# Query norms of a decoder layer: one scalar per head instead of a spread factor, in two steps of VectorE

## The chip, the cores and the metric

The kernel runs on one core of a Trainium2 chip. The metric is the device time of one execution in microseconds, the median of several runs. Before the change it is 2815.64 us, the median of three runs (2812.94 to 2818.02).

The engines are named as the profile names them: PE multiplies matrices (PEld loads its weights), DVE is VectorE, ACT is ScalarE, POOL is GpSimd and SP issues transfers. Each engine works off its own list of instructions in order, and waits on semaphores that the others raise.

## The reference, cut to what matters

One decoder layer in fp32: self attention, then attention of 256 queries per batch element (4 elements) to 1601 context rows and the 256 rows themselves, then a router. The change lies in the second attention. Its queries are projected to 32 heads of 128, each query head is divided by its root mean square, and 4 query heads share a key head (8 key heads):

```
def rms_norm(x, w):
    var = jnp.mean(jnp.square(x.astype(jnp.float32)), axis=-1, keepdims=True)
    return (x.astype(jnp.float32) * jax.lax.rsqrt(var + EPS)).astype(x.dtype) * w
...
q = rms_norm(q, q_norm_w)
k = rms_norm(k, k_norm_w)
qg = q.reshape(bsz, KV_HEADS, groups, q_len, HEAD_DIM)
scale = 1.0 / np.sqrt(HEAD_DIM)
scores = jnp.einsum('bhgqd,bhkd->bhgqk', qg, k) * scale
probs = jax.nn.softmax(scores.astype(jnp.float32), axis=-1).astype(q.dtype)
```

The weights w of both norms and the scale are applied elsewhere. What the changed lines compute is the product of each query row with its factor, one number per row and head.

## The kernel before, in words

The work is cut into 32 *units*, one key head of one batch element each, numbered v, and each unit into 30 *steps*, written s. All engines run through the same steps in one Python loop per engine, and a written schedule (`fill`) says which job stands in which step. The position c of a step in its unit is (s + 20) mod 30. The keys of a unit are projected from 20 steps ahead of their first use on, so two or three units are in flight at once.

In every step the attention itself moves on by one tile of 128 keys against 512 columns (2 of the unit's 4 query heads by 256 queries: a pass of 15 tiles, two passes to a unit): PE writes the scores of a tile to S_ps (`scores`, of which there are two banks), ACT copies them to SBUF times the key's factor (L1309), DVE folds them into the running maximum (`raise_max`, L1652), and 18 steps later, when the maximum of the pass is known, DVE shifts the tile (`shift`, L1636), ACT takes the exponential (L1323, and for some tiles L1322 a rounded copy P_hi), POOL forms the remainder P_lo = P - P_hi (L888) for these tiles and adds the tile to the row sums acc (L906), and PE multiplies with the values (`pv`). PE may write scores s only after the maximum has taken scores s - 2, since S_ps has two banks. Tiles without P_hi are multiplied in full fp32 (L1001) and cost POOL only the addition.

The queries of a unit come in two halves of 128 rows, t = 0 and 1, each with all 4 heads. At c = 1 and 3 (t = 0) and at c = 7 and 9 (t = 1) PE projects them into a bank K_ps; ACT squares them, DVE sums the squares and copies the rows to the SBUF tile natq[t] (`sum_squares`, L1667), ACT and POOL make the eight factors rq (one column for each t and head; POOL's last step is L930, tile rq). Then DVE multiplies natq by rq (`normalise`, L1675), in the step 4 behind c = 9, that is c = 13. At c = 15 PE transposes the first two heads of both t (job QT, `turn_queries`, L1111), for which it waits until both are done:

```
e.wait_ge(s_nat, 2 * v + 2)
```

and at c = 27 the other two heads. PE takes its jobs in order: while it waits there, nothing behind it starts.

In a step DVE does, in this order: `shift`, `raise_max`, sums of squares, the drains of PE's results (among them the y addition, L1753), the values' low parts, `normalise`, the reciprocal's work, and smaller parts that are spread over the run (later self attention, the router).

Of the kernel before, what the change touches and what calls it, by code (L numbers as in the profile page):

```python
# [20 lines left out]
ALU = mybir.AluOpType  # L21
ACT = mybir.ActivationFunctionType
AX = mybir.AxisListType
P = 128
# [21 lines left out]
def layer(nc, x_in, sWq, sbq, sWk, sbk, sWv, sbv, ctx_in, Wq, Wk, Wv, Wo, qw, kw, x1, y_out, Wr, rb, eb, final):  # L46
    B, L, E = ctx_in.shape
    S = x1.shape[1]
    HD = P
    KVH = Wk.shape[1] // HD  # L50
    GR = Wq.shape[1] // HD // KVH
    C = E // P
    TPB = S // P
# [96 lines left out]
    def fill(s):  # L150
        if s < CYCLE_0:
            return OPENING.get(s, [])
        v, c = divmod(s + AHEAD, CYCLE)
        b, h = divmod(v, KVH)
        jobs = []
        if c % 2 == 0:
            jobs.append(("KV", v, c // 2))
        jobs += {
            0: [("KT", v - 1, 3)] if v > 1 else [],
            1: [("Q", v, 0, 0)],  # L160
            3: [("Q", v, 0, 1)],
            5: [("X", b + 1, turn(2 * h)), ("MT", 2 * v - 2)],
            7: [("Q", v, 1, 0)],
            9: [("Q", v, 1, 1)],
            10: [("AT", 2 * v - 3)],
            12: [("RT", 2 * v - 3)],
            11: [("O", 2 * v - 4, 0)],
            13: [("O", 2 * v - 4, 1)],
            15: [("QT", v, 0)],
            17: [("KT", v, 0)],  # L170
            19: [("KT", v, 1)],
            20: [("MT", 2 * v - 1)],
            21: [("O", 2 * v - 3, 0)],
            23: [("O", 2 * v - 3, 1)],
            25: [("AT", 2 * v - 2), ("KT", v, 2)],
            27: [("RT", 2 * v - 2), ("QT", v, 1)],
            29: [("X", b + 1, turn(2 * h + 1))],
        }.get(c, [])

        jobs += ROUTE_PE.get(s, [])  # L180

        def real(job):
            if job[0] == "X":
                return job[1] < B and job[2] < NJ
            if job[0] in ("FR", "FT", "FL", "FW", "FM"):
                return True
            return 0 <= job[1] < (HALVES if job[0] in ("RT", "O", "MT", "AT") else UNITS)
        return [x for x in jobs if real(x)]


    def divided(s):
        return [x[1] for x in fill(s - 6) if x[0] == "RT"]
# [63 lines left out]
    K_AT = {x: n for n, x in enumerate(K_ITEMS)}  # L256
# [19 lines left out]
    def squared(s):  # L276
        return [x for at, x in SQUARED if at == s]

    def rooted(s):
        return [x for at, x in ROOTED if at == s]  # L280


    def pairs(s):
        return [(x[1], x[2] // 2) for x in fill(s) if x[0] == "KV" and (x[2] % 2 or x[2] == NJ - 1)]
# [29 lines left out]
    with ExitStack() as ctx:  # L314
        def sb(name, shape, dt=F32):
            return ctx.enter_context(nc.sbuf_tensor(name, shape, dt))
# [4 lines left out]
        def sem(name):  # L321
            return ctx.enter_context(nc.semaphore(name))
# [27 lines left out]
        natq = [sb(f"natq{i}", [P, GR, HD]) for i in range(TPB)]  # L350
# [61 lines left out]
        rq = sb("rq", [P, 8])  # L412
# [118 lines left out]
        s_kr = sem("K_bank_free")  # L531
# [8 lines left out]
        s_nat = sem("queries_normed")  # L540
# [957 lines left out]
        def _(e):  # L1498
# [114 lines left out]
            def opening_self(part, t, i):  # L1613
                if part == "products":
                    self_products(t)
                elif part == "qk sum":
                    self_qk_sum(t, i)
                elif part == "max":
                    self_max(t)
                elif part == "normalise":  # L1620
                    self_normalise(t)
                elif part == "pv sum":
                    self_pv_sum(t, i)
                elif part == "residual":
                    self_residual(t)
                elif part == "layernorm":
                    self_layernorm(t)

            def shift(t):
                p, j = divmod(t, NJ)  # L1630
                r = rows_of(j)
                if j == 0:
                    e.wait_ge(s_mb, p + 1)
                e.wait_ge(s_cp, t + 1)
                d = row[t % RING][0:r, :]
                e.tensor_tensor(d, d, Mb_ps[0:r, :], ALU.add).then_inc(s_d, 1)  # L1636

            def raise_max(s):
                p, j = divmod(s, NJ)
                v, half = divmod(p, 2)  # L1640
                r = rows_of(j)
                a = top[0:r, :]
                e.wait_ge(s_cp, s + 1)
                src, k = S_ps[s % 2][0:r, :], rk[0:r, v % 2, j:j + 1]
                if j == 0:
                    if p:

                        e.wait_ge(s_ff, F_AT["MT", p - 1] + 1)
                    e.tensor_scalar(a, src, k, None, ALU.mult).then_inc(s_top, 1)
                    return  # L1650
                e.wait_ge(s_top, s)
                e.scalar_tensor_tensor(a, src, k, a, ALU.mult, ALU.max).then_inc(s_top, 1)  # L1652

            def sum_squares(what):
                no = SQ_AT[what]
                e.wait_ge(s_sq, no + 1)
                if what[0] == "K":
                    _, v, g = what
                    k = len(GROUPS[g])
                    e.reduce_sum(ss_k[:, v % 2, 4 * g:4 * g + k], sq[:, 0:k, :], AX.X).then_inc(s_ss, 1)  # L1660
                else:
                    _, v, t = what
                    e.reduce_sum(ss_q[:, 4 * t:4 * t + 4], sq[:], AX.X).then_inc(s_ss, 1)
                    if v:

                        e.wait_ge(s_ff, F_AT["QT", v - 1, 1] + 1)
                    e.tensor_copy(natq[t][:].rearrange("p h d -> p (h d)"), K_ps[K_AT["Q", v, t] % 2][:])\  # L1667
                        .then_inc(s_kr, 1)

            def normalise(v):  # L1670
                e.wait_ge(s_nw, 5 * RT_AT["q", v] + 5)
                e.wait_ge(s_kr, K_AT["Q", v, 1] + 1)
                for t in range(TPB):
                    factor = rq[:, 4 * t:4 * t + 4].unsqueeze(2).to_broadcast([P, GR, HD])
                    e.tensor_tensor(natq[t][:], natq[t][:], factor, ALU.mult).then_inc(s_nat, 1)  # L1675

            def low_values(v, q):
                js = range(2 * q, min(2 * q + 2, NJ))
# [129 lines left out]
            def divide(p):  # L1808
                e.wait_ge(s_rb, 16 * (p + 1))
                e.wait_ge(s_ot, p + 1)  # L1810
                e.tensor_tensor(OT_n[:], OT_n[:], rb_all[:], ALU.mult).then_inc(s_dv, 1)

            def OT_low(p):
                e.wait_ge(s_oh, p + 1)
                e.tensor_tensor(OT_lo[:].rearrange("p g q -> p (g q)"), OT_n[:],
                                f(OT_hi[:]).rearrange("p g q -> p (g q)"), ALU.subtract).then_inc(s_ol, 1)

            for s in STEPS:
                for part, t, i in SELF_AT[s]:
                    opening_self(part, t, i)  # L1820
                if 0 <= s - WAIT < NS:
                    shift(s - WAIT)
                if 0 <= s - 1 < NS:
                    raise_max(s - 1)
                for what in squared(s - 1):
                    sum_squares(what)
                for x in fill(s - 1):
                    if x[0] not in ("KV", "Q"):
                        drain(x)
                for v, q in pairs(s - 1):  # L1830
                    low_values(v, q)
                for kind, v in rooted(s - 4):
                    if kind == "q":
                        normalise(v)
                for p in divided(s - 2):
                    OT_low(p)
                for p in divided(s):
                    divide(p)
                for part, t, i in LATER[s]:
                    later(part, t, i)  # L1840
                for part, b in ROUTE[s]:
                    if part == "stats":
                        x2_stats(b, 2 * b)
                    elif part == "apply":
                        x2_apply(b, 2 * b)
                    elif part == "shift":
                        router_shift(b)
                    elif part == "softmax":
                        router_softmax(b)
                    elif part == "top":  # L1850
                        router_top(b)
                    elif part == "final stats":
                        x2_stats(b, 2 * b + 1)
                    elif part == "final apply":
                        x2_apply(b, 2 * b + 1)
# [32 lines left out]
```

## Time and profile before

| | |
|---|---|
| median of three runs | 2815.64 us (2812.94 to 2818.02) |
| the profiled execution | 2816.99 us, of which 2815.2 us are its span |
| PE busy | 2720.3 us (97%), mean granted clock 0.986 of full speed |
| POOL busy | 2377.3 us (84%) |
| DVE busy | 2221.7 us (79%) in 3596 instructions |
| ACT busy | 2029.4 us (72%) |
| natq times rq, L1675 | 64 instructions, 99.6 us |

The span is the time from the first to the last instruction of the profiled execution. A group's idle time is the time its engine waited just before it. A duration in the trace runs from the start of an instruction to its end and holds the time in which it was started but could not go on; two instructions of DVE in a row overlap a little in the records.

### The profile page before, as it was taken

How to read it: one execution, taken by the hardware profiler on the slowest of the kernel's cores; microseconds unless marked ns; L12 is line 12 of the kernel's file. 1: busy time of each engine (PE TensorE's matmuls, PEld its weight loads, DVE VectorE, ACT ScalarE, POOL GpSimd, SP SyncE). 2: the span in 40 equal slices, each digit the busy share in tenths (PEclk: the TensorE clock that was granted, in tenths of full speed). 3: DMA queues.
4: the chain of work that ended last, by engine and by line, in shares of the span. 5: the costliest groups of instructions: out<-in, count | busy, mean ns of one | idle time of the engine just before them, and what ended most of it. 6: DMA issues, size and time to landing. Idle time of an engine off the chain costs nothing.

```text
span 2815.2 us, 47816 instructions
## 1 busy us (share of the span) xinstructions
PE 2720.3 (97%) x14812; PEld 2220.4 (79%) x14812; DVE 2221.7 (79%) x3596; ACT 2029.4 (72%) x3945; POOL 2377.3 (84%) x2320
## 2 busy tenths in 40 slices
PE   7899999999999999999999999999999999999974
PEld 5777878777878888888888888888888888888853
DVE  5577888888778878888778887787778888788873
ACT  3577777777767777777777777777777777777771
POOL 4399999898888888878889988888898888888893
PEclk9999999999999999999999999999999999999996
DMA  6756565565555454555545455554455445344310
GB/s 234 253 184 216 193 221 193 195 213 184 183 178 200 160 177 169 182 177 196 178 147 193 167 189 174 179 184 165 156 173 173 154 158 180 124 165 150 117 42 26
DMA packets 159434, 485.64 MB, mean 173 GB/s; under 512 B 16839, under 2 KB 27849, under 8 KB 159182
## 3 DMA queue, kind: packets, MB, share of 16 engines
q1 hardware_dynamic: 157592, 481.01, 50.5%
q8 instruction: 121, 1.98, 0.3%
q10 hardware_dynamic: 1590, 1.58, 0.2%
q14 instruction: 131, 1.07, 0.1%
HBM read 403.09 MB, written 79.43 MB: 171 GB/s over the span
## 4 chain that ended last, share of the span: by engine, by line
PE 79%; POOL 9%; issue 6%; DVE 4%; ACT 2%; DMA 1%; SPq 0%; POOLq 0%; ACTq 0%; DVEq 0%
PE K_ps L971 9%; PE K_ps L973 9%; PE K_ps L972 9%; PE OT_ps L1001 7%; PE S_ps L971 6%; PE S_ps L973 6%; PE S_ps L972 6%; POOL acc L906 5%; PE OT_ps L971 5%; PE OT_ps L972 4%; PE OT_ps L973 4%; POOL P_lo L888 2%; PE F_ps L971 2%; PE F_ps L972 2%; PE F_ps L973 2%
## 5 line engine op out<-in xcount | busy, mean ns | idle before, releaser
L906 POOL TENSOR_TENSOR acc<-acc,scores 128x512 f32<-128x512 f32 (+1 forms) x832 | 1120.8, 1347 | 40.4 <-ACT scores L1323 10.1
L888 POOL TENSOR_TENSOR P_lo<-scores,P_hi 128x512 fp32r<-128x512 f32 x672 | 898.4, 1337 | 211.3 <-ACT scores L1323 210.3
L1652 DVE SCALAR_TENSOR_TENSOR running_max<-S_ps,rk,running_max 128x512 f32<-128x512 f32 (+1 forms) x896 | 669.0, 747 | 250.2 <-ACT scores L1309 247.8
L1636 DVE TENSOR_TENSOR scores<-scores,Mb_ps 128x512 f32<-128x512 f32 (+1 forms) x960 | 648.7, 676 | 134.4 <-PE Mb_ps L1127 134.3
L1309 ACT ACTIVATE scores<-S_ps,rk 128x512 f32<-128x512 f32 (+1 forms) x960 | 651.6, 679 | 139.8 <-PE S_ps L973 120.1
L1323 ACT ACTIVATE scores<-scores 128x512 f32<-128x512 f32 (+1 forms) x960 | 596.9, 622 | 59.2 <-DVE scores L1636 57.1
L1322 ACT ACTIVATE P_hi<-scores 128x512 fp32r<-128x512 f32 x672 | 423.1, 630 | 293.7 <-DVE scores L1636 213.9
L971 PE MATMUL S_ps<-QT_hi,KT_hi 128*128 128x512 f32 (+1 forms) x960 | 496.9, 518 | 14.8 <-DVE running_max L1652 13.0
L971 PE MATMUL K_ps<-Wkv_hi,kvT 128*128 128x256 f32 (+1 forms) x1664 | 470.9, 283 | 2.4 <-DVE kvT L1709 2.4
L973 PE MATMUL K_ps<-Wkv_hi,kvT 128*128 128x256 f32 (+1 forms) x1664 | 471.1, 283 | 0.0
L972 PE MATMUL K_ps<-Wkv_lo,kvT 128*128 128x256 f32 (+1 forms) x1664 | 470.3, 283 | 0.0
L973 PE MATMUL S_ps<-QT_hi,KT_lo 128*128 128x512 f32 (+1 forms) x960 | 380.6, 396 | 0.0
L972 PE MATMUL S_ps<-QT_lo,KT_hi 128*128 128x512 f32 (+1 forms) x960 | 379.3, 395 | 0.0
L971 PEld LDWEIGHTS K_ps<-Wkv_hi,kvT 128*128 128x128 f32 (+1 forms) x1664 | 310.3, 186 | 22.4 <-DVE kvT L1709 2.8
L972 PEld LDWEIGHTS K_ps<-Wkv_lo,kvT 128*128 128x128 f32 (+1 forms) x1664 | 310.3, 186 | 20.1
L971 PE MATMUL OT_ps<-P_hi,V_hi 128*128 128x512 f32 x672 | 290.3, 432 | 31.0 <-POOL P_lo L888 30.8
L973 PEld LDWEIGHTS K_ps<-Wkv_hi,kvT 128*128 128x128 f32 (+1 forms) x1664 | 310.7, 187 | 0.0
L1001 PE MATMUL OT_ps<-scores,V_full 128*128 128x512 f32 (+1 forms) x576 | 296.7, 597 | 0.0
L971 PEld LDWEIGHTS S_ps<-QT_hi,KT_hi 128*128 128x128 f32 (+1 forms) x960 | 178.1, 186 | 119.3 <-DVE running_max L1652 46.5
L972 PE MATMUL OT_ps<-P_lo,V_hi 128*128 128x512 f32 x672 | 266.6, 397 | 0.0
L973 PE MATMUL OT_ps<-P_hi,V_lo 128*128 128x512 f32 x672 | 266.0, 396 | 0.0
L972 PEld LDWEIGHTS S_ps<-QT_lo,KT_hi 128*128 128x128 f32 (+1 forms) x960 | 178.9, 186 | 92.4 <-issue 64.1
(226 smaller groups left out, 4666.8 us busy)
## 6 DMA issues: line engine op xcount, KB each, us to landing
kvT<-kvT_scratch SPq DMA_DIRECT2D x403, 512.0 KB, 3.7
Wq_hi<-weight_halves_scratch SPq DMA_DIRECT2D x48, 512.0 KB, 5.4
Wq_lo<-weight_halves_scratch SPq DMA_DIRECT2D x48, 512.0 KB, 6.6
Wo_hi<-weight_halves_scratch SPq DMA_DIRECT2D x48, 512.0 KB, 4.7
Wo_lo<-weight_halves_scratch SPq DMA_DIRECT2D x48, 512.0 KB, 5.6
kvT_scratch<-built SPq DMA_DIRECT2D x45, 512.0 KB, 4.3
rinv_spread<-rinv_scratch SPq DMA_DIRECT2D x64, 256.0 KB, 4.8
Wkv_hi<-weight_halves_scratch SPq DMA_DIRECT2D x24, 512.0 KB, 5.6
```

The costliest lines, as they stand in the source:

```text
L888: e.tensor_tensor(P_lo[n % PB][0:r, :], prob(t)[0:r, :], f(P_hi[n % PB][0:r, :]), ALU.subtract)\
L906: e.tensor_tensor(a[0:r, :], a[0:r, :], prob(t)[0:r, :], ALU.add).then_inc(s_acc, 1)
L971: e.matmul(out, l_hi, r_hi, start=first, stop=False)
L972: e.matmul(out, l_hi, r_lo, start=False, stop=False)
L973: return e.matmul(out, l_lo, r_hi, start=False, stop=last)
L1001: ins = e.matmul(OT_ps[:], V_full[v % 2][0:r, FULL[v].index(j), :], row[t % RING][0:r, :], start=first, stop=last)
L1309: e.activation(row[s % RING][0:r, :], S_ps[s % 2][0:r, :], ACT.Copy, scale=rk[0:r, v % 2, j:j + 1])\
L1322: e.activation(P_hi[n % PB][0:r, :], d, ACT.Exp)
L1323: e.activation(d, d, ACT.Exp).then_inc(s_p, 1)
L1636: e.tensor_tensor(d, d, Mb_ps[0:r, :], ALU.add).then_inc(s_d, 1)
L1652: e.scalar_tensor_tensor(a, src, k, a, ALU.mult, ALU.max).then_inc(s_top, 1)
```

## The change

`normalise` takes one half of the queries, t. The two operations over 128x512, in which the factor is spread along the 128 columns of each head, become eight over 128x128, each with a column of rq as scalar per partition. The half t = 1 is multiplied one step later than t = 0, whose place stays. The semaphore s_nat still counts two per unit, one for each half, raised by the last of its four heads.

```
-            def normalise(v):
+            def normalise(v, t):
                 e.wait_ge(s_nw, 5 * RT_AT["q", v] + 5)
-                e.wait_ge(s_kr, K_AT["Q", v, 1] + 1)
-                for t in range(TPB):
-                    factor = rq[:, 4 * t:4 * t + 4].unsqueeze(2).to_broadcast([P, GR, HD])
-                    e.tensor_tensor(natq[t][:], natq[t][:], factor, ALU.mult).then_inc(s_nat, 1)
+                e.wait_ge(s_kr, K_AT["Q", v, t] + 1)
+                for h in range(GR):
+                    ins = e.tensor_scalar(natq[t][:, h, :], natq[t][:, h, :], rq[:, 4 * t + h:4 * t + h + 1], None, ALU.mult)
+                ins.then_inc(s_nat, 1)
...
-                for kind, v in rooted(s - 4):
-                    if kind == "q":
-                        normalise(v)
+                for t in range(TPB):
+                    for kind, v in rooted(s - 4 - t):
+                        if kind == "q":
+                            normalise(v, t)
```

The lists of PE, ACT and SP stay as they were, and POOL's work too. On DVE, in a unit in the middle of the run (L1748 copies the reciprocals of the row sums, L1636 is the shift, L1652 the running maximum, L1753 the y addition; L1674 is the new line), before (-) and now (+):

```order
 L1652 SCALAR_TENSOR_TENSOR running_max<-S_ps,rk,running_max 128x512
 L1748 COPY rrow<-F_ps 4x128
-L1675 TENSOR_TENSOR natq<-natq,rq 128x512 x2
-L1636 TENSOR_TENSOR scores<-scores,Mb_ps 128x512
-L1652 SCALAR_TENSOR_TENSOR running_max<-S_ps,rk,running_max 128x512
-L1753 TENSOR_TENSOR y<-y,F_ps 128x512
+L1674 TENSOR_SCALAR natq<-natq,rq 128x128 x4
+L1636 TENSOR_TENSOR scores<-scores,Mb_ps 128x512
+L1652 SCALAR_TENSOR_TENSOR running_max<-S_ps,rk,running_max 128x512
+L1753 TENSOR_TENSOR y<-y,F_ps 128x512
+L1674 TENSOR_SCALAR natq<-natq,rq 128x128 x4
 L1636 TENSOR_TENSOR scores<-scores,Mb_ps 128x512
```

The first half stands where the pair stood, the second behind the shift, the maximum and the y addition of the next step.

On DVE in the opening, where the queries of unit 0 are made (L1692 and L1684 store values, L1709 drains a transposed tile of rows, L1715 one of keys, L1719 the first transposed queries):

```order
 L1692 COPY V_full<-K_ps 128x256
 L1709 TENSOR_TENSOR kvT<-F_ps,kvT 128x512
-L1675 TENSOR_TENSOR natq<-natq,rq 128x512 x2
+L1674 TENSOR_SCALAR natq<-natq,rq 128x128 x4
 L1715 TENSOR_TENSOR KT_lo<-F_ps,KT_hi 128x512
 L1709 TENSOR_TENSOR kvT<-F_ps,kvT 128x512
 L1684 TENSOR_TENSOR V_lo<-K_ps,V_hi 128x256
+L1674 TENSOR_SCALAR natq<-natq,rq 128x128 x4
 L1719 SCALAR_TENSOR_TENSOR QT_lo<-F_ps,qkw,QT_hi 128x512
 L1649 TENSOR_SCALAR running_max<-S_ps,rk 128x512
```

Here the second half comes behind three drains, right ahead of the drain of the transposed queries that PE makes from it.

## Rows read from the trace of the kernel before

**Rows 1.** The page, busy time, share of the span and instructions of each engine.

```profile
PE 2720.3 (97%) x14812; PEld 2220.4 (79%) x14812; DVE 2221.7 (79%) x3596; ACT 2029.4 (72%) x3945; POOL 2377.3 (84%) x2320
```

**Rows 2.** Busy time by stretch; columns named in the first row.

```profile
core 0: us, PE busy (x) PEld busy (x) DVE busy (x) ACT busy (x) POOL busy (x), PEclk, DMA share, GB/s
...
200.00:450.00 250.00, 247.32 (x1337) 198.81 (x1337) 203.13 (x331) 189.01 (x358) 234.48 (x216) 1.00 0.60 205
...
1700.00:1950.00 250.00, 250.00 (x1411) 210.72 (x1410) 197.72 (x313) 194.26 (x382) 223.57 (x221) 1.00 0.53 179
```

**Rows 3.** PE's waits from 150 to 2700 us: total, times, longest.

```profile
PE OT_ps L971 <- POOL P_lo L888: 11.2, 15, 1.9
PE S_ps L971 <- DVE running_max L1652: 10.7, 10, 1.8
```

**Rows 4.** DVE's groups by line and shape: busy us, mean ns, idle before.

```profile
L1675 DVE TENSOR_TENSOR natq<-natq,rq 128x512 f32<-128x512 f32 x64 | 99.6, 1595 | 1.5 <-POOL rq L930 1.0
```

**Rows 5.** Single lines of DVE: duration ns minimum/median/maximum, first and last start.

```profile
L1675 DVE TENSOR_TENSOR natq<-natq,rq x64: 669/1764/2155, 83.7 to 2633.0; 128x512 f32<-128x512 f32 x64
...
L1566 DVE TENSOR_SCALAR scores<-scores x2: 547/547/547, 56.9 to 62.7; 128x512 f32<-128x512 f32 x2
...
L1806 DVE TENSOR_SCALAR self_small<-self_small x4: 160/1245/1246, 2248.4 to 2802.2; 128x2 f32<-128x2 f32 x4
...
L1604 DVE TENSOR_SCALAR self_small<-self_small x6: 153/154/156, 305.3 to 1566.4; 128x1 f32<-128x1 f32 x6
```

**Rows 6.** Timeline of unit 21 around natq: start, duration, engine, [idle before].

```profile
1802.43 1.29 POOL L888 TENSOR_TENSOR P_lo<-scores,P_hi 128x512 fp32r<-128x512 f32 x1
1802.63 3.34 DVE L1675 TENSOR_TENSOR natq<-natq,rq 128x512 f32<-128x512 f32 x2
...
1803.46 0.62 ACT L1323 ACTIVATE scores<-scores 128x512 f32<-128x512 f32 x1
...
1803.68 1.74 POOL L906 TENSOR_TENSOR acc<-acc,scores 128x512 f32<-128x512 f32 x1
...
1805.38 1.75 POOL L888 TENSOR_TENSOR P_lo<-scores,P_hi 128x512 fp32r<-128x512 f32 x1
...
1805.89 0.68 DVE L1636 TENSOR_TENSOR scores<-scores,Mb_ps 128x512 f32<-128x512 f32 x1
...
1806.49 0.74 DVE L1652 SCALAR_TENSOR_TENSOR running_max<-S_ps,rk,running_max 128x512 f32<-128x512 f32 x1
...
1806.60 0.63 ACT L1323 ACTIVATE scores<-scores 128x512 f32<-128x512 f32 x1 [1.95 <-DVE scores L1636]
...
1807.08 4.19 POOL L906 TENSOR_TENSOR acc<-acc,scores 128x512 f32<-128x512 f32 x3
...
1807.15 0.67 DVE L1753 TENSOR_TENSOR y<-y,F_ps 128x512 f32<-128x512 f32 x1
...
1808.26 0.40 PE L971 MATMUL S_ps<-QT_hi,KT_hi 128*128 128x512 f32 x1
...
1808.95 0.60 PE L1111 MATMUL F_ps<-ident,natq 128*128 128x128 f32 x4
```

**Rows 7.** Timeline, two tensor_scalars of DVE in a row beside POOL's P_lo.

```profile
2194.61 1.98 DVE L1776 TENSOR_SCALAR w_stage<-w_stage,self_small 128x512 f32<-128x512 f32 x2
2194.71 1.59 POOL L888 TENSOR_TENSOR P_lo<-scores,P_hi 128x512 fp32r<-128x512 f32 x1 [1.58 <-ACT scores L1323]
```

**Rows 8.** Timeline of PE, first and last of seven waits for P_lo.

```profile
243.07 0.50 PE L971 MATMUL OT_ps<-P_hi,V_hi 128*128 128x512 f32 x1 [1.35 <-POOL P_lo L888]
...
833.45 0.50 PE L971 MATMUL OT_ps<-P_hi,V_hi 128*128 128x512 f32 x1 [1.32 <-POOL P_lo L888]
```

**Rows 9.** Timeline, three short operations of DVE beside two additions of POOL.

```profile
2320.86 2.71 POOL L906 TENSOR_TENSOR acc<-acc,scores 128x512 f32<-128x512 f32 x2
2320.88 1.29 DVE L36 SCALAR_TENSOR_TENSOR self_small<-self_small 128x2 f32<-128x2 f32 x1
2322.20 0.16 DVE L38 TENSOR_TENSOR self_small<-self_small 128x2 f32<-128x2 f32 x1
2322.40 1.20 DVE L40 SCALAR_TENSOR_TENSOR self_small<-self_small 128x2 f32<-128x2 f32 x1
```

**Rows 10.** Timeline of unit 8, natq beside POOL's P_lo.

```profile
730.37 1.27 DVE L1675 TENSOR_TENSOR natq<-natq,rq 128x512 f32<-128x512 f32 x2
730.44 2.36 POOL L888 TENSOR_TENSOR P_lo<-scores,P_hi 128x512 fp32r<-128x512 f32 x1 [0.20 <-ACT scores L1323]
```

## The prediction

> **What bounds the kernel now.** I began with the busy times [rows 1]: PE is busy 97% of the span, POOL 84%, DVE 79%. An average does not say what one unit (one key head of one batch element, 32 in all) waits for, so I read two stretches next [rows 2]. Between 1700 and 1950 us PE is busy for all of the 250 us at the full granted clock, POOL for 223.57 and DVE for 197.72. The waits of PE between 150 and 2700 us [rows 3] come to little: 11.2 us for POOL's P_lo and 10.7 us for DVE's running maximum. PE therefore sets the time, and the change can gain hardly more than these waits, while anything that makes PE wait in each unit is paid in full.
>
> Then I read the edited line itself. The two multiplications of a unit are 64 in all, 99.6 us of DVE [rows 4], but they are not alike: 0.669 us at the least and 1.764 at the median [rows 5]. The timeline of one late unit shows why [rows 6]. POOL is in a P_lo subtraction when DVE comes to natq at 1802.63. DVE finishes the pair only at 1805.97, while POOL's next two operations last 1.74 and 1.75 us instead of 1.29. The two engines take turns: natq waits for P_lo, acc waits about 0.45 us for natq, the second natq waits for acc, and the next P_lo waits about 0.45 us again. An operation of DVE that lies wholly in SBUF and one of POOL exclude each other here.
>
> What is on the path after it: PE's scores of 1808.26 need the running maximum that DVE ends at 1806.49 + 0.74 = 1807.23, 1.0 us of slack. PE's transpose of natq stands at 1808.95 [rows 6], for which both halves have been ready since 1805.97, 3.0 us of slack. That slack is what the change spends.
>
> **The change part by part.** *Removed:* two tensor_tensor of 128x512. *Added:* eight tensor_scalar of 128x128 from SBUF to SBUF with one scalar per partition. The trace has none of that shape. Its neighbours are 0.547 us for 128x512 with two scalars and 0.154 us for 128x1 [rows 5]. In between, 0.154 + 127/511 x 0.393 = 0.25 us. Starts on DVE overlap by 0.08 us (natq ends at 1805.97, the next one starts at 1805.89 [rows 6]), so alone one takes 0.17 us, and a half of four 0.7 us, against 0.59 us for one old operation alone. Without POOL the edit is worth nothing either way.
>
> *With POOL* the question is how often the eight wait. That tensor_scalar also excludes POOL is in the trace: the 128x2 one of L1806 takes 1.245 us at the median and 0.160 at the least [rows 5], and of the back-to-back pair on w_stage the second is held by a P_lo that asked during the first and got in between: 1.98 us for both, the P_lo 1.59 instead of 1.30 [rows 7]. The section "Who interferes with whom" of the Trainium skill's page "SBUF — State Buffer" says that a tensor_scalar which uses both read ports, and a tensor_tensor with two SBUF inputs, exclude GpSimd for a whole instruction; by that rule each of the four may lose a turn of its own, and the sum stays what the rows below make it. The trace agrees, with the 1.98 us above.
>
> So I count turns, not bytes, in the unit of [rows 6]; a POOL operation is taken as 1.30 us and a short DVE one, once let in, as 0.10 us. First half, in its old place: P_lo ends at 1803.72, first head done 1803.82; acc to 1805.1, second head 1805.2. The next tile's exponential is ready at 1803.46 + 0.62 = 1804.08, so its P_lo is queued too: to 1806.5, third head 1806.6; its acc to 1807.9, fourth head 1808.0. That is 2.0 us later than the 1805.97 in which both halves were done.
>
> Queued behind it on DVE: the shift of the scores 1808.0 to 1808.6, the running maximum to 1809.3, the y addition to 1809.9. PE's scores at 1808.26 wait for that maximum, 1.0 us. The second half is moved behind these, one step later, past shift, maximum and y. It starts at 1809.8. The shifted tile's exponential (0.63 us on ACT [rows 6]) gives POOL an acc from about 1809.35 to 1810.65, so the first head ends at 1810.75; no further tile is ready for POOL, because DVE has shifted none, and the other three follow at 0.17 us each: 1811.3. PE has its transpose at 1808.95, and waits until 1811.3: 2.35 us in all, the 1.0 us at the scores included. ACT, POOL and DVE are behind by the same amount, so nothing comes back before the next unit, where the same happens.
>
> Sum: 31 units after the opening x 2.35 = +73 us. The opening's unit counts once and has no POOL work to take turns with, I leave it at nothing. In return, seven waits of PE for P_lo, 17 to 20 us behind a normalisation in units 2 to 9, the first 1.35 and the last 1.32 us [rows 8], 5.1 us together, should vanish, since POOL gets that time while PE stands. Net +68 us.
>
> Bounds of the price per unit. Low: if the first half ends no later than the pair did (POOL has little queued), the second starts at 1807.82 behind y and meets one POOL operation: 1807.82 + 1.30 + 0.10 + 0.5 = 1809.7, 0.75 us late; 31 x 0.75 - 5 = +18 us. High: the second half meets one POOL operation more, 2.35 + 1.4 = 3.75 us; 31 x 3.75 = +116 us. I take the middle, which is the replayed unit.
>
> The profiled execution took 2816.99 us (span 2815.2 and 1.8 around it), 1.35 above the median of the runs. 2817.0 + 68 - 1.4 gives 2884 us.
>
> **The rivals.** *1. Two heads per turn.* After acc, and before the next acc, a short operation did slip in: of the three of L36, L38 and L40 the first waits 1.29 us, the second runs freely in 0.16, and only the third waits again, 1.20 us [rows 9]. If two of our heads get in per turn, the first half ends at 1805.5, the second at about 1809.9, and PE waits 0.95 us: 31 x 0.95 - 5 = +24, 2840 us. Against it: there POOL's second acc waits for its first, while here P_lo and acc alternate without that wait, and in [rows 7] POOL came in between two.
>
> *2. DVE keeps the port for all four.* Once the pair of natq ran through in 1.27 us while the P_lo behind it took 2.36 [rows 10]. Then the first half waits only for the P_lo that runs and ends at 1803.72 + 0.7 = 1804.4; shift, maximum and y end by 1806.3; POOL's delayed P_lo and acc end at 1807.0, the second half at 1807.7, before 1808.95. PE then waits for nothing new, and the seven old waits go in part: 2812 to 2816 us. Against it: the median of 1.764 us [rows 5] says that taking turns is the common case.
>
> *3. No exclusion, a gain.* If 128x128 tensor_scalars did not meet POOL at all, a half would take 0.7 us instead of 1.7, POOL would win back 2 x 0.45 us per unit, and PE's 5.1 us of P_lo waits would go with half a microsecond at the maximum: 2816.99 - 5.6 - 1.4 = 2810 us. Against it stands L1806: 128x2 waits, whereas the six 128x1 of L1604 stay at 0.153 to 0.156 [rows 5]. In "VectorE: DVE Perf Modes", section "The perf-mode tier table (the rule you actually need)", the Trainium skill gives fp32 tensor_scalar in SBUF twice the rate of tensor_tensor; by that rule alone the heads would be the cheaper way, and the time this rival's 2810 us. The 0.547 us for 128x512 against 0.669 for the old operation agree with a faster rate [rows 5].
>
> *4. More turns lost*, above the high bound: a POOL operation more in each half, beyond 2933 us.
>
> **How the numbers follow.** Forecast with its own range 2840 to 2933: 0.58. Rival 1, 2835 to 2845: 0.14. Rival 2: 0.14, a third of it with a gain beyond 0.2%. Rival 3: 0.08. Rival 4: 0.06. About 0.2% (5.6 us) is what a measurement of this kernel can tell from no change. Slower by more than that: 0.58 + 0.14 + 0.06 = 0.78. Faster: 0.08 + 0.05 = 0.13. Within it: 0.09. The likeliest case gives 2884. For 8 in 10 the range must reach down into rival 2, 2812, and up to 2925, leaving out rival 3, rival 4 and the thin ends.
>
> **What would show it.** Right: natq appears 256 times, many of them at 1.3 to 1.5 us beside some at 0.2; PE shows a new wait of 1 to 3 us per unit for natq at its transpose (L1111 here), and larger ones for the running maximum at the scores; a late unit, from one normalisation to the next, becomes 2 to 2.5 us longer; POOL's operations beside natq lengthen by 0.1 us and no longer by 0.45. Wrong: the first half done in under 2 us, and PE still busy for all of 1700 to 1950 us. The forecast falls if the heads follow each other without POOL in between, or if POOL's queue is found empty when they come.

## The result, and the profile after

The changed kernel takes 2896.42 us, the median of five runs (2891.91 to 2897.77), beside 2816.18 us for the kernel before on the same chip (2812.94 to 2818.55). The ratio is 1.028 with an interval of 1.0266 to 1.0294: 80 us slower, 12 us beyond the forecast of 2884 and inside its range. The profiled execution took 2891.91 us, 4.5 below the median of its kernel; its span is 2890.1, 74.9 us more than before.

The first row of the page, as in [rows 1]:

```profile
PE 2744.9 (95%) x14812; PEld 2221.3 (77%) x14812; DVE 2319.4 (80%) x3788; ACT 2031.3 (70%) x3945; POOL 2350.3 (81%) x2320
```

DVE's 192 additional instructions make it 98 us busier, and POOL became 27 us less busy. So POOL gained from the edit, as one engine by itself; PE, which sets the time, lost. Stretches of 250 us with the columns of [rows 2]:

```profile
200.00:450.00 250.00, 242.80 (x1301) 193.31 (x1300) 211.22 (x342) 184.47 (x347) 224.96 (x207) 0.99 0.57 195
...
1700.00:1950.00 250.00, 245.45 (x1377) 204.33 (x1375) 201.31 (x324) 189.21 (x373) 214.01 (x216) 1.00 0.51 170
```

Between 1700 and 1950 us PE was busy for all 250 us and did 1411 matmuls; now it does 1377. The 34 that are missing are 34 x 250/1411 = 6.0 us, in a stretch of three units. The granted clock is 1.00 in both, so it has no part in this stretch. Between 200 and 450 us it is 0.99 where it was 1.00 before, and the part on the prediction comes back to that. PE's waits from 150 to 2700 us (total, times, longest), to be read against [rows 3]:

```profile
PE F_ps L1111 <- DVE natq L1674: 42.3, 30, 2.4
PE S_ps L971 <- DVE running_max L1652: 19.6, 26, 2.2
PE OT_ps L971 <- POOL P_lo L888: 3.5, 5, 0.9
```

A wait that was not there comes first: the transpose of natq, once in each unit. The wait for the running maximum has nearly doubled, and the one for P_lo has shrunk from 11.2 to 3.5. The edited line, as a group and then as a single line with minimum, median and maximum in ns ([rows 4, 5] have the old one):

```profile
L1674 DVE TENSOR_SCALAR natq<-natq,rq 128x128 f32<-128x128 f32 x256 | 204.7, 858 | 1.5 <-POOL rq L930 1.1
```

```profile
L1674 DVE TENSOR_SCALAR natq<-natq,rq x256: 265/1022/1714, 82.8 to 2712.0; 128x128 f32<-128x128 f32 x128
```

An operation with a quarter of the columns takes 265 ns when nothing is in its way, and 858 ns in the mean: the heads are mostly waiting. What they wait for stands in the timeline of the unit that was replayed in the prediction, unit 21 ([rows 6] is the same place before):

```profile
1853.31 1.29 POOL L888 TENSOR_TENSOR P_lo<-scores,P_hi 128x512 fp32r<-128x512 f32 x1
...
1853.51 4.93 DVE L1674 TENSOR_SCALAR natq<-natq,rq 128x128 f32<-128x128 f32 x4
...
1854.55 1.30 POOL L906 TENSOR_TENSOR acc<-acc,scores 128x512 f32<-128x512 f32 x1
...
1855.81 1.29 POOL L888 TENSOR_TENSOR P_lo<-scores,P_hi 128x512 fp32r<-128x512 f32 x1
...
1857.06 1.29 POOL L906 TENSOR_TENSOR acc<-acc,scores 128x512 f32<-128x512 f32 x1
...
1858.36 0.67 DVE L1636 TENSOR_TENSOR scores<-scores,Mb_ps 128x512 f32<-128x512 f32 x1
...
1858.95 0.74 DVE L1652 SCALAR_TENSOR_TENSOR running_max<-S_ps,rk,running_max 128x512 f32<-128x512 f32 x1
...
1859.61 0.67 DVE L1753 TENSOR_TENSOR y<-y,F_ps 128x512 f32<-128x512 f32 x1
...
1859.75 0.50 PE L971 MATMUL S_ps<-QT_hi,KT_hi 128*128 128x512 f32 x1 [0.46 <-DVE running_max L1652]
1859.77 1.28 POOL L906 TENSOR_TENSOR acc<-acc,scores 128x512 f32<-128x512 f32 x1 [1.42 <-ACT scores L1323]
...
1860.21 1.51 DVE L1674 TENSOR_SCALAR natq<-natq,rq 128x128 f32<-128x128 f32 x4
...
1861.64 0.67 DVE L1636 TENSOR_TENSOR scores<-scores,Mb_ps 128x512 f32<-128x512 f32 x1
1861.78 0.65 PE L1111 MATMUL F_ps<-ident,natq 128*128 128x128 f32 x4 [1.06 <-DVE natq L1674]
```

Four operations of POOL stand beside the four heads of the first half, one for each, and none of the four is longer than 1.30 us. The half takes 4.93 us; before, both halves together took 3.34. Shift, maximum and y follow in the order of the program, and PE's scores wait 0.46 us for that maximum. The second half meets one addition of POOL, takes 1.51 us, and PE waits another 1.06 us at its transpose. In the middle of the program the second half is dearer. Unit 16 of the changed kernel:

```profile
1429.81 2.72 POOL L906 TENSOR_TENSOR acc<-acc,scores 128x512 f32<-128x512 f32 x2
1429.89 2.93 DVE L1674 TENSOR_SCALAR natq<-natq,rq 128x128 f32<-128x128 f32 x4
...
1435.66 2.92 DVE L1674 TENSOR_SCALAR natq<-natq,rq 128x128 f32<-128x128 f32 x4
1435.75 1.33 POOL L888 TENSOR_TENSOR P_lo<-scores,P_hi 128x512 fp32r<-128x512 f32 x1 [3.21 <-ACT scores L1323]
...
1437.05 1.25 POOL L906 TENSOR_TENSOR acc<-acc,scores 128x512 f32<-128x512 f32 x1
...
1438.64 0.66 PE L1111 MATMUL F_ps<-ident,natq 128*128 128x128 f32 x4 [1.96 <-DVE natq L1674]
```

The first half finds POOL with two additions and nothing behind them, and loses two turns. At the second half P_lo and acc are both ready, two turns are lost again, and PE waits 1.96 us at the transpose. Fourteen units (1, 2 and 6 to 17) have such a second half of 2.5 to 2.9 us, the other seventeen after the opening one of 1.51 or 1.52.

### The profile page after: what moved, and what is told of

It is laid out like the page before. It is cut to its first block, busy times and chain, and to the rows that moved or that the text cites. A ratio compares the mean times of both kernels' runs of the same rounds, so it can differ in the third digit from the quotient of the medians.

```text
span 2890.1 us, 48040 instructions
## 1 busy us (share of the span) xinstructions
PE 2744.9 (95%) x14812; PEld 2221.3 (77%) x14812; DVE 2319.4 (80%) x3788; ACT 2031.3 (70%) x3945; POOL 2350.3 (81%) x2320
## 4 chain that ended last, share of the span: by engine, by line
PE 61%; POOL 14%; issue 12%; DVE 10%; ACT 2%; DMA 1%; SPq 0%; POOLq 0%; ACTq 0%; DVEq 0%
POOL acc L906 9%; PE K_ps L971 7%; PE K_ps L972 7%; PE K_ps L973 7%; PE OT_ps L1001 6%; DVE natq L1674 5%; PE S_ps L971 5%; PE S_ps L973 5%; PE S_ps L972 5%; PE OT_ps L971 4%; PE OT_ps L972 3%; PE OT_ps L973 3%; POOL P_lo L888 3%; DVE running_max L1652 1%; PE F_ps L971 1%
## 5 line engine op out<-in xcount | busy, mean ns | idle before, releaser
L906 POOL TENSOR_TENSOR acc<-acc,scores 128x512 f32<-128x512 f32 (+1 forms) x832 | 1106.3, 1330 | 108.1 <-ACT scores L1323 83.9
L1652 DVE SCALAR_TENSOR_TENSOR running_max<-S_ps,rk,running_max 128x512 f32<-128x512 f32 (+1 forms) x896 | 668.4, 746 | 243.5 <-ACT scores L1309 240.9
L1636 DVE TENSOR_TENSOR scores<-scores,Mb_ps 128x512 f32<-128x512 f32 (+1 forms) x960 | 647.8, 675 | 130.7 <-PE Mb_ps L1127 130.7
```

Of the source, the lines that this page charges most:

```text
L906: e.tensor_tensor(a[0:r, :], a[0:r, :], prob(t)[0:r, :], ALU.add).then_inc(s_acc, 1)
```

## The experiments

Theory A is the prediction's: each of the eight short operations gives POOL a turn, and what the four turns push back on DVE reaches PE. Theory B: the price comes from the second half being one step later, close to PE's transpose. Theory C: a tensor_scalar per head is dear in itself, with or without POOL. The ratios are to the kernel before, timed on the same chip: 2817.16 us in the median (15 runs) for experiments 1 to 4, 2814.62 (15 runs) for 5 to 7.

**1. All eight heads in the old step.** The move is undone, the eight operations stay.

```diff
                 for t in range(TPB):
-                    for kind, v in rooted(s - 4 - t):
+                    for kind, v in rooted(s - 4):
```

> The form alone: eight products of one head each, all in the old step (c = 13), nothing moved. Turns theory (each short operation loses a turn to POOL as long as POOL has tiles queued): the first four end as late as in the changed kernel (4.9 us), the other four find POOL's queue empty and add 0.8 us; the running maximum of the next step comes 2.3 us later than before, PE waits 1.3 to 1.5 us per unit at the scores, not at the transpose: 31 x 1.45 - 5 = +40, 2850 to 2862 us. Rival (the cost comes from moving the second half one step later): the heads in their old place cost little, 2812 to 2825 us, and PE waits for nothing new.

Measured: 2863.05 us, ratio 1.0167 (1.0153 to 1.0181), 45.9 us slower than before and 1 us above the range expected. Unit 21, from the timeline:

```profile
1829.48 5.71 DVE L1674 TENSOR_SCALAR natq<-natq,rq 128x128 f32<-128x128 f32 x8
...
1836.50 0.50 PE L971 MATMUL S_ps<-QT_hi,KT_hi 128*128 128x512 f32 x1 [1.24 <-DVE running_max L1652]
```

Eight heads take only 0.78 us more than four did. By then POOL has nothing left to do, because its next tile needs a shift that stands behind the heads on DVE. PE has no wait at the transpose any more, and waits 1.24 us for the maximum instead. So the heads alone, without the move, cost more than half of the loss.

**2. The move alone.** Two operations of 512 columns as before, the second one step later.

```diff
-                for h in range(GR):
-                    ins = e.tensor_scalar(natq[t][:, h, :], ...)
-                ins.then_inc(s_nat, 1)
+                factor = rq[:, 4 * t:4 * t + 4].unsqueeze(2).to_broadcast([P, GR, HD])
+                e.tensor_tensor(natq[t][:], natq[t][:], factor, ALU.mult).then_inc(s_nat, 1)
```

> The move alone: two 128x512 products with the spread factor as before, the second one step later. Turns theory: each half loses one turn, 1.75 us, the first half ends 1.7 us earlier than the pair did, the second ends before PE's transpose: no new wait of PE, the waits for P_lo shrink, 2806 to 2817 us. Rival (the place of the second half is what costs): PE waits 1.07 us per unit at the transpose as in the changed kernel, 2845 us or more.

Measured: 2817.99 us, ratio 1.0002 (0.9993 to 1.0011), no change and 1 us above the range expected. The waits for P_lo, which were to shrink, did not: 13.0 us from 150 to 2700 us against 11.2. Unit 21:

```profile
1802.82 1.66 DVE L1674 TENSOR_TENSOR natq<-natq,rq 128x512 f32<-128x512 f32 x1
...
1806.25 1.19 DVE L1674 TENSOR_TENSOR natq<-natq,rq 128x512 f32<-128x512 f32 x1
...
1809.14 0.60 PE L1111 MATMUL F_ps<-ident,natq 128*128 128x128 f32 x4
```

The second half ends at 1807.44, 1.7 us ahead of a transpose that has no wait in its row. Theory B falls: the move costs nothing while each half is one operation. The two parts of the change don't add up, though: 45.9 us for the heads, 0.8 for the move, 80.2 for both. In one step the later heads run while POOL is out of work; moved behind a shift of DVE they meet POOL with a new tile, and lose one turn or two more.

**3. A whole half, then four heads.** The first half is one operation, the second is four.

```diff
+                if t == 0:
+                    factor = rq[:, 4 * t:4 * t + 4].unsqueeze(2).to_broadcast([P, GR, HD])
+                    e.tensor_tensor(natq[t][:], natq[t][:], factor, ALU.mult).then_inc(s_nat, 1)
+                else:
                     for h in range(GR):
```

> First half as one 128x512 product in the old place, second half as four heads one step later. Turns theory: the first half loses one turn, so DVE comes to the second half 3 us earlier than in the changed kernel and finds POOL's queue still filled with three operations: three turns lost there, done 0.6 to 0.8 us after PE wants it: +0.7 x 31 - 5 = +17, 2825 to 2845 us. Rival (a fixed cost for each short operation): half of the change's loss, +40, 2856 us, with 0.4 us more for every head, turn or not.

Measured: 2842.62 us, ratio 1.0095 (1.0081 to 1.0109), as expected. Unit 21:

```profile
1819.73 1.67 DVE L1675 TENSOR_TENSOR natq<-natq,rq 128x512 f32<-128x512 f32 x1
...
1823.17 3.41 DVE L1678 TENSOR_SCALAR natq<-natq,rq 128x128 f32<-128x128 f32 x4
...
1826.64 0.66 PE L1111 MATMUL F_ps<-ident,natq 128*128 128x128 f32 x4 [0.42 <-DVE natq L1678]
```

The half of 512 columns takes 1.67 us where the four heads took 4.93. The other half now comes earlier, loses more turns (3.41 us), and still costs PE only 0.42 us at the transpose.

**4. The transpose one step later.** If the new wait at the transpose were the loss, one more step of slack would return it.

```diff
-            15: [("QT", v, 0)],
+            16: [("QT", v, 0)],
```

> The changed kernel with PE's transpose of the first two heads one step later (c = 16 in place of 15). Theory A (DVE is late as a whole; the wait at the transpose only comes first): the maximum that DVE makes right behind the second half is wanted by the scores of step 16, so PE waits there instead: 2880 to 2896 us, the wait for natq gone and the one for the running maximum grown by about as much. Theory B (the wait at the transpose is a loss of its own): 46 us of it go, 2850 to 2862 us.

Measured: 2909.81 us, ratio 1.0334 (1.032 to 1.0348), 13.4 us slower than the changed kernel. Neither theory had said that. PE's largest wait from 150 to 2700 us, and then unit 21:

```profile
PE S_ps L971 <- DVE running_max L1652: 74.7, 59, 2.9
```

```profile
1871.76 0.50 PE L971 MATMUL S_ps<-QT_hi,KT_hi 128*128 128x512 f32 x1 [0.49 <-DVE running_max L1652]
...
1875.06 0.50 PE L971 MATMUL S_ps<-QT_hi,KT_hi 128*128 128x512 f32 x1 [1.65 <-DVE running_max L1652]
...
1877.30 0.60 PE L1111 MATMUL F_ps<-ident,natq 128*128 128x128 f32 x4
```

The wait at the transpose is gone, and the next scores wait 1.65 us in its place. They come 9.58 us after natq began at 1865.48; in the changed kernel the scores of that step come at 1863.04, 9.53 us after 1853.51. So what holds PE is DVE's whole chain, from the first head to the maximum one step later; the transpose is only the first matmul that asks for a late result. Per unit the kernel is 84.03 - 83.54 = 0.49 us longer. My reading, which was not tried by itself, is that PE used to do the four transposes while the chain was not yet done, and now does them behind it.

**5. POOL made short, in both kernels.** P_lo (after its first three tiles) and acc (after its second) work on 8 of 512 columns. Their number and order stay, so POOL still asks as often, for 0.20 us at a time.

```diff
+                w = slice(0, QW if n < PB else 8)
-                e.tensor_tensor(P_lo[n % PB][0:r, :], prob(t)[0:r, :], f(P_hi[n % PB][0:r, :]), ALU.subtract)\
+                e.tensor_tensor(P_lo[n % PB][0:r, w], prob(t)[0:r, w], f(P_hi[n % PB][0:r, w]), ALU.subtract)\
...
-                e.tensor_tensor(a[0:r, :], a[0:r, :], prob(t)[0:r, :], ALU.add).then_inc(s_acc, 1)
+                e.tensor_tensor(a[0:r, 0:8], a[0:r, 0:8], prob(t)[0:r, 0:8], ALU.add).then_inc(s_acc, 1)
```

The kernel before with this edit:

> The kernel before with POOL's two big operations cut short: P_lo (after the first three) and the row sums acc (after the second tile) take 8 of 512 columns; the rest of both is left out. POOL then has little to exclude DVE with. Turns theory: natq takes 0.67 us each, PE's few waits for P_lo go, 2790 to 2812 us. It serves as the other one's measure.

The changed kernel with it:

> The changed kernel with the same two operations of POOL cut to 8 of 512 columns. Turns theory: the four heads of a half take 0.8 us in all, no new wait of PE, the time equals that of the kernel before so cut, within 5 us. Rival (eight short operations and the later place cost by themselves): 30 us or more above it.

Measured: 2760.57 us (ratio 0.9808, 0.9795 to 0.9822) and 2764.40 us (0.9821, 0.9807 to 0.9834). Between the two the change costs 3.8 us, no longer 80. Theory C falls. The natq rows of unit 21 in the changed kernel with a short POOL, then in the kernel before with it:

```profile
1788.81 0.85 DVE L1675 TENSOR_SCALAR natq<-natq,rq 128x128 f32<-128x128 f32 x4
```

```profile
1786.08 1.27 DVE L1676 TENSOR_TENSOR natq<-natq,rq 128x512 f32<-128x512 f32 x2
```

Free of POOL, four heads take 0.85 us and the old pair 1.27. Both kernels fell further than the 2790 to 2812 us that I had expected of the one without the change: a shorter POOL also removes waits for P_lo that have nothing to do with natq: 25 us of the 57 between the two profiled spans are won by the start of the last natq (2633.0 before, [rows 5], 2608.1 with a short POOL), the rest behind it, where PE waits 19.6 us for P_lo from 2700 us on in the kernel before. The comparison between the two stands.

**6. The eight products on ACT.** ACT multiplies by the same scalar per partition, behind its copy of the scores.

```diff
+                for h in range(GR):
+                    ins = e.activation(natq[t][:, h, :], natq[t][:, h, :], ACT.Copy, scale=rq[:, 4 * t + h:4 * t + h + 1])
+                ins.then_inc(s_nat, 1)
```

> The eight products of a unit on ACT instead of DVE (a copy with one scalar per partition, as its score copies use), half 0 at c = 13, half 1 at c = 14, behind the score copy of the step. Turns theory: ACT does not take turns with POOL, a head costs 0.28 us of ACT, DVE is rid of 3.3 us per unit, PE waits for nothing new: 2803 to 2817 us. Rival (what hurts is any late half 1, or small operations as such): PE waits for natq at the transpose and the time is 2840 us or more.

Measured: 2812.93 us, ratio 0.9995 (0.9986 to 1.0004), no change from before. The group of the line, and a half of unit 21:

```profile
L1394 ACT ACTIVATE natq<-natq,rq 128x128 f32<-128x128 f32 x256 | 81.2, 391 | 0.0
```

```profile
1801.41 1.27 ACT L1394 ACTIVATE natq<-natq,rq 128x128 f32<-128x128 f32 x4
...
1801.80 1.30 POOL L888 TENSOR_TENSOR P_lo<-scores,P_hi 128x512 fp32r<-128x512 f32 x1
```

A head takes 0.39 us where 0.28 was expected; the half runs through beside a P_lo in 1.27 us, and the P_lo takes its usual 1.30. The same eight products in two steps cost nothing on an engine that takes no turns with POOL. That is also the answer to whether DVE had been the bound before: relieved of natq altogether, it makes the kernel no faster by what can be measured.

**7. Two operations per half.** Two heads in one tensor_tensor of 256 columns.

```diff
-                for h in range(GR):
-                    ins = e.tensor_scalar(natq[t][:, h, :], ...)
+                for h in range(0, GR, 2):
+                    factor = rq[:, 4 * t + h:4 * t + h + 2].unsqueeze(2).to_broadcast([P, 2, HD])
+                    ins = e.tensor_tensor(natq[t][:, h:h + 2, :], natq[t][:, h:h + 2, :], factor, ALU.mult)
```

> Two 128x256 products with the spread factor per half, the second half one step later: a dose between one and four. Turns theory: first half two turns, 3.0 us; the second half starts 4.9 us behind the first's start, meets two more operations of POOL, done 7.3 us behind it against 6.3 where PE wants it: 0.9 us x 31 - 5 = +23, 2830 to 2848 us. Rival (tensor_scalar with a scalar operand is at fault, not the number of operations): 2812 to 2822 us.

Measured: 2842.37 us, ratio 1.01 (1.0085 to 1.0116), as expected. Unit 21:

```profile
1817.58 2.81 DVE L1675 TENSOR_TENSOR natq<-natq,rq 128x256 f32<-128x256 f32 x2
...
1818.64 1.47 POOL L906 TENSOR_TENSOR acc<-acc,scores 128x512 f32<-128x512 f32 x1
...
1822.17 2.35 DVE L1675 TENSOR_TENSOR natq<-natq,rq 128x256 f32<-128x256 f32 x2
...
1824.58 0.66 PE L1111 MATMUL F_ps<-ident,natq 128*128 128x128 f32 x4 [0.51 <-DVE natq L1675]
```

With the same bytes and the same steps, one operation in a half costs 0.8 us of the kernel's time (experiment 2), two cost 27.8, four cost 80.2. The first half of this unit takes 1.66, 2.81 and 4.93 us in turn: some 1.1 us for each operation more, which is near a POOL operation. That is the count of turns, and not the kind of operation, since tensor_tensor pays them as well.

The late unit ties the runs together. Its length is the start of unit 21's natq less that of unit 20's; 31 times the excess is held against the time measured.

| kernel | unit 20, us | over before | x 31 | measured over before |
|---|---|---|---|---|
| before | 81.36 | | | |
| 2, move alone | 81.36 | 0.00 | 0 | 0.8 |
| 3, whole half, four heads | 82.15 | 0.79 | 24.5 | 25.5 |
| 7, two per half | 82.28 | 0.92 | 28.5 | 27.8 |
| 1, heads in one step | 82.89 | 1.53 | 47.4 | 45.9 |
| changed kernel | 83.54 | 2.18 | 67.6 | 80.2 |
| 4, transpose later | 84.03 | 2.67 | 82.8 | 92.7 |

In all but the last two rows the late unit gives the whole to 1.5 us. In those two it misses 10 to 13 us. They are also the two kernels in which the granted clock fell most often: by the clock records of the traces, between the first and the last natq it stood at 1.2 GHz for 41.0 and 44.4 us, against 13.7 us before and 10.2 to 23.9 in the other rows. What such a stretch costs stands below, with the term that was mis-sized.

## Why the prediction was right, and where it was short

*The bound.* PE sets the time and has hardly a wait to give back: right for the units. With natq off DVE (experiment 6) or moved (experiment 2) the time stayed within 0.2%. The waits had been read up to 2700 us only; behind that PE waits another 19.6 us for P_lo, which this change does not touch.

*The edit at nothing without POOL.* Right: 3.8 us with a short POOL. Four heads alone were taken at 0.7 us and take 0.85.

*One turn of POOL for each short operation.* Right for the first half of the late units, where four operations of POOL stand beside four heads. It takes 4.93 us against 5.37 predicted (1802.63 to 1808.0). The step that said a POOL operation is followed by 0.10 us of a head was too dear: POOL's starts are 1.25 us apart in unit 21 (1853.31, 1854.55, 1855.81, 1857.06), and its operations take 1.29 or 1.30, no longer than with DVE out of the way. In the Trainium skill, page "SBUF — State Buffer", section "Who interferes with whom", the engine that comes second is blocked fully and not slowed. For DVE the trace agrees, a head waits out a whole operation of POOL: four heads in 4.93 us, where they take 0.85 beside a short POOL. POOL's own loss shows only for wide operations: 1.75 us beside 512 columns [rows 6], 1.47 beside 256 (experiment 7), 1.25 to 1.33 beside 128 in the two units shown.

*What it does to PE.* The shape was right, a small wait at the maximum and a larger one at the transpose. From the start of natq, the scores came at 6.24 us (5.63 before, 6.63 predicted), the transpose at 8.27 (6.32 before, 8.67 predicted), and the unit grew by 2.18 us against 2.35. Nothing came back before the next unit: right, by the table. Calling the transpose the place of the loss was only half of it. Experiment 4 shows that DVE's chain up to the next maximum would have held PE as long.

*The credit of 5 us for P_lo.* Right in kind: 11.2 us became 3.5, so 7.7.

*The term that was mis-sized.* That the second half meets one POOL operation holds in 17 of 31 units; in the 14 others it meets two, and the prediction had replayed one late unit for all. From the starts of natq, units 1 to 17 grew by (1601.73 - 143.07) - (1558.19 - 142.62) = 43.1 us, 2.53 each, even with the P_lo waits that went there. Units 18 to 30 grew by (2704.04 - 1601.73) - (2631.44 - 1558.19) = 29.1 us, 2.24 each. The forecast had 17 x 2.35 - 5 = 35.0 and 13 x 2.35 = 30.6: 8.1 us too little, and 1.5 too much. The opening and the end add 2.7 us where one more unit at 2.35 was counted. So the profiled execution lies 7 us above its forecast; the other 5.5 us of the 12 are the position of the two profiled executions to their medians (1.4 above before, 4.5 below after), which a forecast can't know.

The second half alone does not explain the 8.1 us. Of the 14 units where it meets two operations, six (6, 8, 10, 11, 14 and 15) grew by 1.69 us in the mean, less than the 2.35 that were forecast, since the first half is often shorter there (2.93 us in unit 16). The other eight (1, 2, 7, 9, 12, 13, 16 and 17) grew by 3.26. What sets these eight apart is the granted clock, for which the prediction had no term. In unit 16 the wait of 1.96 us at the transpose ends at 1438.64; the same matmul of PE ahead of the wait and behind it, and a stretch with the columns of [rows 2]:

```profile
1436.05 0.39 PE L972 MATMUL S_ps<-QT_lo,KT_hi 128*128 128x512 f32 x1
...
1440.95 0.63 PE L972 MATMUL S_ps<-QT_lo,KT_hi 128*128 128x512 f32 x1
```

```profile
1439.45:1442.86 3.41, 3.41 (x10) 2.35 (x9) 3.41 (x7) 3.38 (x8) 2.42 (x2) 0.50 0.22 87
```

For 3.41 us the granted clock is 0.50, that is 1.2 GHz. Each of the eight units has such a stretch, begun within 1.4 us of the end of a wait of PE of 1.7 to 2.3 us; together they are 30.7 us, against none in the same units before. Waits as long in units 6, 10, 14 and 15 (1.9 to 2.4 us) were not followed by one. What a stretch costs can be read from the kernel before, in its units 26 and 28, where PE waits the same 1.76 us for the running maximum, and only unit 26 has 3.41 us at 1.2 GHz behind it:

```profile
2207.56:2294.21 86.65, 84.89 (x477) 71.59 (x476) 69.40 (x118) 62.85 (x123) 72.28 (x73) 0.98 0.43 146
2377.91:2462.83 84.92, 83.16 (x476) 70.05 (x475) 70.16 (x118) 62.40 (x123) 72.67 (x73) 1.00 0.43 148
```

Unit 26 is 1.73 us longer, half of the stretch; the changed kernel, without such a stretch there, takes 87.51 us for either. By that the 30.7 us cost some 15 us, an estimate, and the turns alone made units 1 to 17 some 28 us longer where the forecast had 35.0. That the sum came so near is in part luck: the turns of the middle units were taken too dear, and the clock behind the new waits, which made up for it, was left out. No run holds the clock and keeps the waits, so the split rests on these two units and was not tried by itself. With a short POOL neither kernel has such a stretch between units 1 and 30.

*The rivals.* No exclusion (2810 us) fell with experiment 5: the exclusion is what costs. DVE keeping its place through four heads (2812 to 2816) is not seen in the late units. Two heads per turn (2840) is not seen in the late first halves, where each head loses a turn. It is seen where POOL has two additions and no P_lo: in the first half of unit 16 the heads, one by one, take 1.30, 0.27, 1.32 and 0.27 us, so two get in per addition, as in [rows 9]. In its second half, beside P_lo and acc, they take 0.28, 1.31, 1.30 and 0.27. POOL had only two operations to give in both, so the halves take 2.93 and 2.92 us all the same. A POOL operation more in each half (beyond 2933) is seen in the second halves of 14 units only. The forecast's own range was begun at 2840, though its low bound of +18 us gives 2834; the measured time lies above both.

## What to carry to other kernels

Where two engines take turns for a shared path, count the instructions that ask and not their bytes: four short ones in a row beside a busy POOL cost four turns, one wide one costs one, and the faster rate of the short one counts for nothing. Before splitting an operation on an in-order engine, read from the timeline what the engine beside it has queued at that place, in an early, a middle and a late unit: one late unit gave the mechanism, but neither the waits of 2 us in the middle units nor the clock that fell behind them. And a wait that appears at one instruction is where lateness first shows: giving that instruction more slack (experiment 4) moves the wait, and can lose the work that was done inside it.

## What the runs showed that was not expected

A short operation of DVE costs POOL hardly anything: 128 columns leave it at 1.25 to 1.33 us in the units shown, where 256 columns cost it 0.17 and 512 columns 0.45. DVE pays for the sharing alone there, which is why POOL became less busy while the kernel became slower. The same 128x128 product takes 391 ns in the mean on ACT and 265 ns at the least on DVE; beside a busy POOL the slower engine is the cheaper one, 858 ns being DVE's mean. And a wait of 2 us can cost PE more than 2 us: in eight units a stretch of 3.41 us or more at 1.2 GHz goes with it, worth about half its length by units 26 and 28 of the kernel before.
